# Maxima of an attention's scores shared between three engines, and the values' product issued in halves

### Which function is being tuned?

```python
B, N, C = 4, 1024, 128; HEADS = 16; hd = 8; scale = hd ** -0.5
q = split_heads(_mlp(x, q_w1, q_b1, q_w2, q_b2))
k = split_heads(_mlp(x, k_w1, k_b1, k_w2, k_b2))
v = split_heads(_mlp(x, v_w1, v_b1, v_w2, v_b2))
attn = jnp.einsum('bhqd,bhkd->bhqk', q, k) * scale
attn = jax.nn.softmax(attn, axis=-1)
out = jnp.einsum('bhqk,bhkd->bhqd', attn, v)
```

### What was edited?

Eight of the 64 maxima products of a unit (items 0, 2, 12, 14, 32, 34, 44, 46, in four pairs that cover the two key halves of the same queries and head) are no longer reduced by DVE from PSUM. ACT copies both halves of a pair into one SBUF buffer of 128 x 1024, in the steps in which the products are made, ahead of the step's exponential. POOL folds the buffer with two levels of max(a - z, 0) + z, first 512 columns on 512, then 256 on 256, three instructions a level. DVE reduces the 256 columns that are left, 16 items after the pair's first. The column of the pair's second item is set once to a very low number. A bank of a copied item is freed by ACT's count (`d_copied`), not DVE's. The product of the values is issued in two halves of 256 queries in consecutive steps, but for the first and last key tile of each sum, which stay whole in one step. The semaphore `tri_made` is merged into `sel_made`.

```diff
+COPIED = (0, 12, 32, 44)
+SHORT = {begin + 16: begin for begin in COPIED}
...
+        CB = [moe_w[:, i * 2 * BLK:(i + 1) * 2 * BLK] for i in range(len(COPIED))]
...
+        def copied_at(u, i):
+
+            return i // 32 * 2 + (i % 32 > 10) if u and (i in COPIED or i - 2 in COPIED) else None
...
             def item(u, i):
                 take((u, i))
-                give((u, i))
+                if copied_at(u, i) is None:
+                    give((u, i))
+                else:
+                    copy[u, i] = len(copy)
+                    frees[bank_of[u, i]] = (len(fill), "d_copied", copy[u, i] + 1)
+                if u and i in SHORT:
+                    give(("short", u, SHORT[i]))
+                if u == 1 and i in COPIED:
+                    give(("preset", i))
...
+            def fold(u, begin):
+
+                j = (u - 1) * len(COPIED) + COPIED.index(begin)
+                cb = CB[j % len(COPIED)]
+                pool.wait_ge(M["d_copied"], COPY[u, begin + 2] + 1)
+                for level in range(2):
+                    w = BLK >> level
+                    a, z = cb[:, 0:w], cb[:, BLK:BLK + w] if level == 0 else cb[:, w:2 * w]
+                    done = j * 6 + level * 3
+                    pool.tensor_tensor(a, a, z, ALU.subtract).then_inc(M["d_folded"], 1)
+                    pool.wait_ge(M["d_folded"], done + 1)
+                    pool.tensor_scalar(a, a, 0.0, None, ALU.max).then_inc(M["d_folded"], 1)
+                    pool.wait_ge(M["d_folded"], done + 2)
+                    pool.tensor_tensor(a, a, z, ALU.add).then_inc(M["d_folded"], 1)
+                    if level == 0:
+                        pool.wait_ge(M["d_folded"], done + 3)
+
+            fold(1, COPIED[0])
+            fold(1, COPIED[1])
             for u in range(1, UNITS):
                 if u >= 2:
                     stage_values(u // NG, u % NG)
-                for pair in range(2):
-                    maximum_parts(u, pair)
+                maximum_parts(u, 0)
+                fold(u, COPIED[2])
+                fold(u, COPIED[3])
+                maximum_parts(u, 1)
+                if u + 1 < UNITS:
+                    fold(u + 1, COPIED[0])
+                    fold(u + 1, COPIED[1])
...
+            def copy_item(u, i):
+                if copied_at(u, i) is None:
+                    return
+                act.wait_ge(M["d_maxfill"], FILL[u, i] + 1)
+                if u > 1 and i in COPIED:
+                    act.wait_ge(M["d_maxread"], READ["short", u - 1, i] + 1)
+                half = (i not in COPIED) * BLK
+                act.activation(CB[copied_at(u, i)][:, half:half + BLK], bank(BANK[u, i]), ACT.Copy).then_inc(M["d_copied"], 1)
+
             def exp_unit(u):
                 nxt = u < UNITS - 1
                 for s in range(STEPS):
+                    if item_at(u, s, 0):
+                        copy_item(*item_at(u, s, 0))
...
-            def values(k):
+            def values(k, half):
 
                 u, qh, kt = k // (2 * BT), k // BT % 2, k % BT
-                pe.wait_ge(M["d_read"], ring(u, 2 * k % STEPS + 1, u < UNITS - 1) + 1)
-                if k % (2 * BT) == 0:
-                    pe.wait_ge(M["d_vunit"], u + 1)
-                if kt == 0:
-                    pe.wait_ge(M["d_osb"], u * 2 + qh)
+                if half == 0:
+                    pe.wait_ge(M["d_read"], ring(u, 2 * k % STEPS + 1, u < UNITS - 1) + 1)
+                    if k % (2 * BT) == 0:
+                        pe.wait_ge(M["d_vunit"], u + 1)
+                    if kt == 0:
+                        pe.wait_ge(M["d_osb"], u * 2 + qh)
+                whole = kt in (0, BT - 1)
+                if half and whole:
+                    return
+                w = BLK if whole else BLK // 2
                 for j in range(G):
-                    p0 = (2 * k + j // 2) % PBUFS * 2 * BLK + j % 2 * BLK
-                    last = pe.matmul(PS[32 * j:32 * j + VW, 6 * BLK:7 * BLK], v_unit[u % 2][:, (kt * G + j) * VW:(kt * G + j + 1) * VW],
-                                     PB[:, p0:p0 + BLK], start=(kt == 0), stop=(kt == BT - 1))
-                last.then_inc(M["d_pv"], 1)
+                    p0 = (2 * k + j // 2) % PBUFS * 2 * BLK + j % 2 * BLK + half * w
+                    last = pe.matmul(PS[32 * j:32 * j + VW, 6 * BLK + half * w:6 * BLK + (half + 1) * w],
+                                     v_unit[u % 2][:, (kt * G + j) * VW:(kt * G + j + 1) * VW], PB[:, p0:p0 + w],
+                                     start=(kt == 0), stop=(kt == BT - 1))
+                if half or whole:
+                    last.then_inc(M["d_pv"], 1)
...
-                    if s % 2 and step >= 3:
-                        values((step - 3) // 2)
+                    if step >= 3:
+                        values((step - 3) // 2, 1 - s % 2)
...
             def reduce_item(u, i):
-                dve.wait_ge(M["d_maxfill"], FILL[u, i] + 1)
-                dve.tensor_reduce(m_2[:, i:i + 1], bank(BANK[u, i]), AX_X, ALU.max).then_inc(M["d_maxread"], 1)
+                if copied_at(u, i) is None:
+                    dve.wait_ge(M["d_maxfill"], FILL[u, i] + 1)
+                    dve.tensor_reduce(m_2[:, i:i + 1], bank(BANK[u, i]), AX_X, ALU.max).then_inc(M["d_maxread"], 1)
+                if u and i in SHORT:
+                    begin = SHORT[i]
+                    dve.wait_ge(M["d_folded"], 6 * ((u - 1) * len(COPIED) + COPIED.index(begin) + 1))
+                    dve.tensor_reduce(m_2[:, begin:begin + 1], CB[copied_at(u, begin)][:, 0:BLK // 2], AX_X, ALU.max)\
+                       .then_inc(M["d_maxread"], 1)
                 if i == 32:
                     join_maxima(u, 0, READ[u, 31] + 1)
+                if u == 1 and i in COPIED:
+                    dve.memset(m_2[:, i + 2:i + 3], GONE).then_inc(M["d_maxread"], 1)
```

More of the change, by code:

```diff
@@ L268, in adaln_two_layers @@
             ld_x ld_cond ld_l0 ld_moe ld_l1 ld_ffn
-            filled_sb ident_made band_made sel_made tri_made
+            filled_sb ident_made band_made sel_made
             rows_made ks_made
@@ L277, in adaln_two_layers @@
             c_vturned c_v9 d_vunit
-            d_maxfill d_maxread d_nmax d_nstep d_nm3 d_fill d_read d_pv d_osb d_orec
+            d_maxfill d_maxread d_copied d_folded d_nmax d_nstep d_nm3 d_fill d_read d_pv d_osb d_orec
             mod_rows_mm mod_rows filled
@@ L319, in item_at @@
             return (v, i) if v < UNITS else None
+        def copied_at(u, i):
+            return i // 32 * 2 + (i % 32 > 10) if u and (i in COPIED or i - 2 in COPIED) else None
         def count_banks():
-            fill, read, bank_of, free = {}, {}, {}, {}
-            frees = {which: 0 for which in (0, 6) + MAXBANKS}
+            fill, read, bank_of, free, copy = {}, {}, {}, {}, {}
+            frees = {which: (0, "d_maxread", 0) for which in (0, 6) + MAXBANKS}
             def take(key):
                 which = BANK0[key[1]] if key[0] == 0 else min(MAXBANKS, key=lambda w: frees[w])
-                fill[key], bank_of[key], free[key] = len(fill), which, frees[which]
+                bank_of[key], free[key] = which, frees[which][1:]
+                fill[key] = len(fill)
             def give(key):
                 read[key] = len(read)
-                frees[bank_of[key]] = read[key] + 1
+                if key in bank_of:
+                    frees[bank_of[key]] = (len(fill), "d_maxread", read[key] + 1)
             def item(u, i):
                 take((u, i))
-                give((u, i))
+                if copied_at(u, i) is None:
[7 more added lines that the diff above has]
+                    give(("preset", i))
             def sums(u, qh):
@@ L355, in count_banks @@
             sums(UNITS - 1, 1)
-            return fill, read, bank_of, free
-        FILL, READ, BANK, FREE = count_banks()
+            return fill, read, bank_of, free, copy
+        FILL, READ, BANK, FREE, COPY = count_banks()
         block = ctx.enter_context(nc.Block())
@@ L490, in _ @@
             pool.affine_select(out=before[:, :], in_=before[:, :], compare_op=ALU.is_ge, fill=0.0, base=-1,
-                               pattern=[[1, P]], channel_multiplier=-1).then_inc(M["tri_made"], 1)
+                               pattern=[[1, P]], channel_multiplier=-1).then_inc(M["sel_made"], 1)
             def inverse_root(key, it, n):
@@ L817, in _ @@
                 max_row(0, 0, pair)
+            for i in range(AHEAD):
+                copy_item(1, i)
             act.wait_ge(M["c_stored"], NBLK * 2 * NT * 16 + 1)
@@ L1106, in max_scores @@
                     pe.wait_ge(d_loaded[slot], (u // NG + 1) * 8 * 16)
-                if FREE[u, i]:
-                    pe.wait_ge(M["d_maxread"], FREE[u, i])
+                read_by, count = FREE[u, i]
+                if count:
+                    pe.wait_ge(M[read_by], count)
                 rows = slice(hh * TILE_ROWS, hh * TILE_ROWS + HR)
@@ L1192, in scores @@
                     last.then_inc(M["d_fill"], 1)
```

(26 more changed lines are left out.)

### What does the profiler show before the change?

One profiled execution on the slowest core, in us unless ns is written; L12 is line 12 of the kernel. 1 busy time (PEld: TensorE's weight loads), 2 busy tenths in 40 slices (PEclk: granted clock), 3 DMA queues, 4 the chain that ended last, 5 costly groups with the idle time before them and its releaser, 6 DMA issues.

```text
span 1655.9 us, 22394 instructions
## 1 busy us (share of the span) xinstructions
PE 1425.1 (86%) x7356; PEld 610.7 (37%) x7356; DVE 1069.1 (65%) x2627; ACT 955.2 (58%) x1264; POOL 323.9 (20%) x455
## 2 busy tenths in 40 slices
PE   4776499999979999999999999999999976409992
PEld 2545255555546544222222222222222225306661
DVE  3432466665533465899999999999999616513334
ACT  1342276667644433477878788787887872104551
POOL 4001110000024342100000000000000003754552
PEclk9997599999989999899999999999999996559996
DMA  9920000000003322200000000000000010133425
GB/s 292 189 69 1 0 1 1 1 1 1 1 0 96 96 67 67 58 20 20 21 20 20 20 20 21 20 20 20 20 1 1 1 52 17 50 94 75 110 55 169
DMA packets 67567, 74.80 MB, mean 45 GB/s; under 512 B 8272, under 2 KB 54385, under 8 KB 67071
## 3 DMA queue, kind: packets, MB, share of 16 engines
q1 hardware_dynamic: 63103, 65.39, 14.5%
q0 software_dynamic: 4352, 8.02, 1.6%
HBM read 37.38 MB, written 36.75 MB: 45 GB/s over the span
## 4 chain that ended last, share of the span: by engine, by line
PE 55%; DVE 28%; issue 7%; ACT 4%; POOL 3%; DMA 1%; DVEq 0%; SPq 0%; POOLq 0%; ACTq 0%
DVE m L1696 20%; PE banks L1204 7%; PE banks L1112 6%; PE banks L1030 6%; PE banks L1098 4%; PE banks L1337 4%; PE banks L1345 3%; PE banks L897 3%; PE banks L898 3%; PE banks L899 3%; PE banks L891 3%; POOL slot_rows L625 2%; PE banks L915 2%; PE banks L1190 2%; PE banks L1053 1%
## 5 line engine op out<-in xcount | busy, mean ns | idle before, releaser
L1696 DVE TENSOR_REDUCE m<-banks 128x1 f32<-128x512 f32 x1024 | 637.0, 683 | 47.1 <-PE banks L1112 47.1
L808 ACT ACTIVATE shared<-banks 128x1024 f32<-128x1024 f32 x512 | 498.0, 1022 | 126.6 <-PE banks L1190 126.6
L1112 PE MATMUL banks<-shared 48*128 48x512 bf16 x1024 | 334.4, 388 | 20.0 <-DVE m L1696 3.8
L1190 PE MATMUL banks<-shared 51*128 51x512 bf16 x1024 | 276.8, 384 | 4.9 <-ACT shared L808 4.0
L1204 PE MATMUL banks<-shared,v_unit 128*9 128x512 f32 x2048 | 268.6, 596 | 0.9 <-ACT shared L808 0.5
L1112 PEld LDWEIGHTS banks<-shared 48*128 48x128 bf16 x1024 | 76.8, 94 | 420.2 <-DVE m L1696 363.6
L1603 DVE TENSOR_TENSOR shared<-shared,banks 128x512 f32<-128x512 f32 x128 | 88.0, 687 | 93.6 <-ACT shared L737 76.0
L1030 PE MATMUL banks<-shared,moe_w 128*128 128x512 f32 x288 | 146.7, 592 | 0.0
L728 ACT ACTIVATE shared<-banks 128x512 f32<-128x512 f32 x144 | 85.8, 596 | 88.7 <-PE banks L899 88.7
L879 ACT ACTIVATE shared<-banks,ffn_b 128x360 f32<-128x360 f32 x96 | 53.9, 561 | 108.2 <-PE banks L1337 107.1
L897 PE MATMUL banks<-part,up_lo 128*128 128x512 f32 x144 | 105.9, 736 | 0.0
(11 more groups left out here) (253 smaller groups left out, 1926.4 us busy)
## 6 DMA issues: line engine op xcount, KB each, us to landing
slot_rows<-far_row SPq DMA_DIRECT2D x1, 8910.0 KB, 63.6
shared<-slot_rows SPq DMA_DIRECT2D x16, 556.9 KB, 7.0
q_parts<-shared SPq DMA_DIRECT2D x48, 128.0 KB, 2.4
k_parts<-shared SPq DMA_DIRECT2D x48, 128.0 KB, 2.4
shared<-q_parts SPq DMA_DIRECT2D x64, 96.0 KB, 2.5
shared<-k_parts SPq DMA_DIRECT2D x64, 96.0 KB, 2.6
token_rows<-zero_row SPq DMA_DIRECT2D x1, 4096.0 KB, 74.5
shared<-token_rows SPq DMA_DIRECT2D x16, 256.0 KB, 6.0
```

What stands on the lines that cost most here:

```text
L808: act.activation(PB[:, p0:p0 + 2 * BLK], bank(pair_of_banks, 2), ACT.Exp, scale=SCALE1).then_inc(M["d_read"], 1)
L1112: pe.matmul(bank(BANK[u, i]), QS[rows, q0:q0 + P], KS[rows, k0:k0 + BLK], start=True, stop=True)\
L1190: last = pe.matmul(bank(first + hh), KS[rows, k0:k0 + P], QM[rows, q0:q0 + BLK], start=True, stop=True)
L1696: dve.tensor_reduce(m_2[:, i:i + 1], bank(BANK[u, i]), AX_X, ALU.max).then_inc(M["d_maxread"], 1)
```

### What were the times without the change?

| what | value |
|---|---|
| median of three runs | 1656.1 us (1656.08 to 1656.7) |
| profiled execution | 1657.65 us, span 1655.9 us |
| PE busy | 1425.1 us (86%) |
| DVE busy | 1069.1 us (65%) |
| ACT busy | 955.2 us (58%) |
| POOL busy | 323.9 us (20%) |
| DVE reductions of the maxima (L1696), 1024 of them | 637.0 us |
| ACT exponentials (L808), 512 of them | 498.0 us |
| PE products of the values (L1204) in the chain that ended last | 7% of the span |
| DVE reductions (L1696) in the chain that ended last | 20% of the span |

### What was expected?

DVE bound the unit (40.5 of 42.4 us); relieved to 37.1 us, it leaves ACT as floor at 38.7 us. Of 3.7 us, 2.1 us a unit arrive, in fifteen units 32 us: 1624 us, range 1607 to 1645.

### Did it help?

New time over old: 0.9895, so faster.

The kernel after takes 1640.0 us (1639.58 to 1640.65), against 1656.4 us for the kernel before in the same comparison: ratio 0.9895, 95% interval 0.988 to 0.9909. The span of the profiled execution fell from 1655.9 to 1638.9 us.

A forecast was written before the change was run, and what follows sets the result against it.

The forecast's parts named there:

- 3.4 us of relief a unit from the copies: On DVE, eight reductions removed, 5.0 us a unit, and four short ones given back, 1.5 us: 40.5 to 37.1 us.
- 1.2 us of cost for the halves with some smoothing: On PE, about 0.1 us more per split product, 1.2 us a unit; the halves spread PE's long product.
- DVE set the pace before: Where the change acts, DVE was busy 40.5 us of a 42.4 us unit, against ACT's 33.9 us.
- ACT becomes the floor: Eight copies of 0.597 us raise ACT from 33.9 to 38.7 us a unit, 3.7 us below the unit before.
- PE stays below ACT: On PE, even with the halves' 1.2 us a unit, work was to stay below ACT's 38.7 us.
- Three banks and a ring of two steps absorb most of that: Buffering evens out alternating ACT-bound and DVE-bound runs of eight steps: 40.3 us a unit, against 44 us without slack.
- POOL's fold: On POOL, operations and gaps of some 0.15 us total about 6 us, fitting narrowly in a 7.5 us window.

### Why was the prediction right in its direction and high in its gain?

The forecast was 1624 us, a gain of 32 us, in a range of 1607 to 1645 us; the kernel after took 1640.0 us, a gain of 16.4 us. The direction was right for a reason that the forecast did not give, and that the time lay in the range was luck: a gain that was forecast as a cost covered a loss that was forecast as the gain.

- **Main cause of the gain: the halves, not the copies.** The kernel before with the product of the values in halves and nothing else takes 1633.5 us, 24.6 us less than the 1658.1 us of the kernel before beside it. The copies and folds alone take 1663.2 us, 5 us more than before, of which about 3 us lie where they act. Together they take 1640.0 us. So beside the halves the copies cost 6.5 us, 5.1 us of it where they act (621.4 against 616.3 us). The forecast had it the other way round: 3.4 us of relief a unit from the copies, and 1.2 us of cost for the halves with some smoothing.
- **That DVE set the pace before was right.** It was busy 20.3 of 21.3 us in half a unit. The rest was nearly all in three short waits for PE, whose product of the values takes 0.97 us in every second step: 0.24 and 0.41 us for a maxima product and 0.25 us for the turn of the sums (PE transposes the finished sums of the products). In halves the product blocks PE for 0.55 us at a time; one wait of 0.55 us is left, DVE's busy time falls by another 0.4 us, and half a unit takes 20.5 us, close to DVE's own work (19.9 us).
- **The step that failed: "ACT becomes the floor" and "PE stays below ACT".** The forecast took 0.22 us of PE for each maxima product, the scores beside it included, 1.85 us for two steps. The chain of waits after shows 0.32 + 0.22 us a step, so with a whole product 2.05 us, and in halves 2 x 1.09 = 2.18 us. PE's content is 37.5 us of a unit of 41.3 us; DVE and ACT are busy for 37.5 and 37.4 us of it. So no engine's amount of work was the floor: the unit is 3.8 us longer than the fullest engine's work, where the forecast allowed 1.6 us (40.3 against 38.7 us). With 24 us more work for ACT, evenly spread, the kernel after took 1640.8 us, 0.8 us longer (2.2 us by the profiles); with 26 us more for PE it took 1656.4 us, 16.4 us longer. PE is the bound after, in most steps.
- **The step that failed too: that most of DVE's relief gets through.** "Three banks and a ring of two steps absorb most of that" was wrong. The copied products lie in steps 8, 9, 14, 15, 24, 25, 30 and 31; there PE needs 1.09 us a step and DVE, with one reduction, 0.62 us. What DVE saves there goes idle. Where DVE is still the bound, around the two whole products, no item is copied. 50 us of reductions added for DVE to the kernel after, in the copy steps, cost 2.6 us; the same added in steps 0 to 3 and 16 to 19 cost 26.7 us.
- **POOL's fold was a little longer than forecast, and it fitted.** Six operations took 1.27, 1.49, 1.27, 0.73, 0.84 and 0.73 us, 6.3 us where 5.0 us was forecast; the gaps were shorter (0.4 us in all, not 0.9), so a fold took 6.7 us against "about 6". The one-input operation took 1.49 us where 0.65 us was forecast. DVE never waited for a fold (0.0 us ahead of 60 short reductions). The Trainium skill, page "GPSIMD Engine Reference", section 3.1, gives about 2.6 cycles an element at 1.2 GHz for an operation with two inputs, which makes 2.2 ns as an estimate; the trace agrees, with (1.27 - 0.73)/256 = 2.1 ns a column.
- **A copy was sized right, what it adds to ACT was not.** A copy lasts 0.61 us, as forecast, but it overlaps its neighbour: the exponential behind one starts 0.47 us after it. Four copies raised ACT's busy time in half a unit from 17.0 to 18.7 us, 1.7 us and not 2.4 us.
- **Why the copies cost time is argued, not shown.** Each holds a bank of the maxima until ACT comes to it. In the profile after, PE's weight loads for maxima waited 14.5 us for these copies between 700 and 1200 us, in 24 half units, and 0.32 us of such a wait stands in the chain of each half unit. The part of half a unit in which it stands takes 11.93 us with copies and halves and 11.54 us with halves alone. No kernel took the holding of the bank away, and none moved the copies to the steps in which DVE is the bound.

### What carries over to other kernels?

Where three engines are all near 90% and coupled by two or three buffers, the amount of work per engine no longer tells what a relief is worth; the order of the work within a period does. Look in the chain for the stretch in which the engine that you want to relieve really holds the others, and take the work away there. And before moving work off the engine that seems to bind, look at what its last short waits stand behind: here one instruction group of 0.97 us, cut in two, was worth more than eight reductions in 64.

### What did the runs show of the hardware?

- Four f32 products side by side take 0.97 us with 512 columns and 0.55 us with 256, not 0.49: each cut costs PE 0.13 us.
- A reduction of 512 columns from PSUM takes 0.68 us alone, and 0.61 us from start to start in a row. One of 256 columns takes 0.41 us from SBUF and 0.42 us from PSUM alone, and either adds 0.33 us in a row.
- On POOL, an operation with one input (max with 0.0) on 128 x 512 f32 took 1.49 us, longer than a subtraction of two such tensors (1.27 us). A plain conversion of 128 x 512 took 0.61 us in an earlier stage, so a conversion is no measure for it.
